# Turning and output products of the second attention in another order over the four 32-partition groups

### What does this kernel compute?

```python
s = jnp.einsum('bihd,bjhd->bhij', k, k) * scale          # strictly below the diagonal
p = e / jnp.where(denom == 0, 1.0, denom)
L = p * beta.transpose(0, 2, 1)[..., None]
A = L + jnp.eye(T, dtype=L.dtype)[None, None]
u = jax.scipy.linalg.solve_triangular(A, v.transpose(0, 2, 1, 3), lower=True)
sc = jnp.einsum('bihd,bjhd->bhij', q, k) * scale          # causal
attn = jax.nn.softmax(sc, axis=-1)
o = jnp.einsum('bhij,bhjd->bihd', attn, u).reshape(B, T, HID)
return o @ Wo
```

### Which lines change?

Three loops of TensorE are put in another order; the products, their operands and their targets stay the same. In `turn_blocks` and `turn_inverse` the loop over the four groups of partitions becomes the inner one. In `attend` the heads go in four sets of four, each set with one head from each group; all first products of a set come ahead of its second ones, and two sets go in each of two steps, where four heads went in each of four steps.

```diff
-        ATTEND = {32 + n: range(4 * n, 4 * n + 4) for n in range(4)}
+
+        FOURS = [range(8 * c + i, 8 * c + 8, 2) for c in range(2) for i in range(2)]
+        ATTEND = {32: FOURS[0:2], 33: FOURS[2:4]}
...
-                    for q in range(P // BLOCK):
-                        rows = slice(BLOCK * q, BLOCK * (q + 1))
-                        for c in range(HB, BLOCK) if part == 0 else ():
-                            pe.matmul(lower_turned[rows, c - HB, :], columns[:, c, :], k.ident[:, BLOCK * q + HB:BLOCK * (q + 1)],
+                    quarters = [slice(BLOCK * q, BLOCK * (q + 1)) for q in range(P // BLOCK)]
+                    for c in range(HB, BLOCK) if part == 0 else ():
+                        for rows in quarters:
+                            pe.matmul(lower_turned[rows, c - HB, :], columns[:, c, :], k.ident[:, rows.start + HB:rows.stop],
                                       start=True, stop=True, skip_group_check=True)
-                        for n, c in enumerate(LEFT[part]):
+                    for n, c in enumerate(LEFT[part]):
+                        for rows in quarters:
                             last = pe.matmul(left_turned[part][rows, n, :], columns[:, c, :], k.ident[:, rows], start=True,
                                              stop=True, skip_group_check=True)
...
-                    for g in range(4):
-                        for r in range(HB):
+                    for r in range(HB):
+                        for g in range(4):
                             last = pe.matmul(inverse_turned[half][BLOCK * g:BLOCK * (g + 1), r, :], rows_of[:, HB * half + r, :],
                                              blocks[:, g, :, :, :], start=True, stop=True, skip_group_check=True)
...
-                    if heads[0] == 0:
+                    if heads[0] == FOURS[0]:
...
-                    for h in heads:
-                        rows = slice(2 * HD * (h % 8 // 2), 2 * HD * (h % 8 // 2 + 1))
-                        at = S * (h // 8)
-                        pe.matmul(k.ps[rows, 7, at:at + S], u_padded(0, h), a[:, h, 0:S], start=h < 8 and h % 2 == 0,
-                                  stop=False, skip_group_check=True)
-                        last = pe.matmul(k.ps[rows, 7, at + P:at + S], u_padded(1, h), a[:, h, S:S + P], start=False,
-                                         stop=True, skip_group_check=True)
-                    if heads[-1] == HN - 1:
+                    for some in heads:
+                        for t in range(TPB):
+                            for h in some:
+                                rows = slice(2 * HD * (h % 8 // 2), 2 * HD * (h % 8 // 2 + 1))
+                                first = S * (h // 8) + P * t
+                                last = pe.matmul(k.ps[rows, 7, first:S * (h // 8 + 1)], u_padded(t, h), a[:, h, S * t:S + P * t],
+                                                 start=h < 8 and h % 2 == 0 and t == 0, stop=t == 1, skip_group_check=True)
+                    if heads[-1] == FOURS[-1]:
                         last.then_inc(o_product, 1)
```

### Where does the old version spend its time?

One profiled execution on the slowest core, in us unless ns is written; L12 is line 12 of the kernel. 1 busy time (PEld: TensorE's weight loads), 2 busy tenths in 40 slices (PEclk: granted clock), 3 DMA queues, 4 the chain that ended last, 5 costly groups with the idle time before them and its releaser, 6 DMA issues. The chain is left out here.

```text
span 1120.3 us, 24515 instructions
## 1 busy us (share of the span) xinstructions
PE 917.9 (82%) x9059; PEld 673.0 (60%) x9059; DVE 643.7 (57%) x1625; ACT 415.4 (37%) x1146; POOL 312.1 (28%) x535
## 2 busy tenths in 40 slices
PE   7898523999999999377868997997988723799997
PEld 4698421666666666265747876876867513455554
DVE  3477576544444443164255474385385666788887
ACT  2443221333333333135564373274240014344544
POOL 0200101445454444234263052062000000244442
PEclk9999755999999999778798898799768565899999
DMA  4000450565555422329251050000000030244441
GB/s 142 6 1 1 148 183 17 132 159 145 146 126 121 102 49 44 81 43 149 67 66 21 3 87 2 2 4 1 3 3 2 3 103 15 85 126 126 126 126 51
DMA packets 65130, 78.92 MB, mean 70 GB/s; under 512 B 20838, under 2 KB 54758, under 8 KB 64774
## 3 DMA queue, kind: packets, MB, share of 16 engines
q1 hardware_dynamic: 56006, 64.83, 22.2%
q0 software_dynamic: 9024, 12.71, 6.6%
HBM read 57.66 MB, written 11.74 MB: 62 GB/s over the span
## 5 line engine op out<-in xcount | busy, mean ns | idle before, releaser
L1615 ACT ACTIVATE a_e<-ps,a_nmax 128x128 f32<-128x128 f32 (+1 forms) x256 | 104.4, 422 | 163.1 <-DVE a_nmax L1661 163.0
L873 PE MATMUL ps<-e_w,e_xgt 128*128 x376 | 159.8, 549 | 1.4 <-ACT e_xgt L924 1.4
L1661 DVE TENSOR_REDUCE a_nmax<-ps 128x2 f32<-128x256 f32 (+1 forms) x128 | 65.2, 551 | 121.3 <-PE ps L1430 119.5
L1928 POOL TENSOR_TENSOR e_wb<-e_staged,one 128x768 bf16<-128x768 f32 x44 | 64.6, 1467 | 132.4 <-PE ps L2020 132.4
L822 POOL DMA_INDIRECT e_total<-e_y,e_ids x47 | 75.8, 1612 | 89.1 <-DMA e_total<-e_y,e_ids 56.2
L873 PEld LDWEIGHTS ps<-e_w,e_xgt 128*128 128x128 f32 x376 | 68.8, 193 | 41.0 <-issue 38.7
L894 PE MATMUL ps<-e_w,e_ht 128*128 x376 | 89.5, 381 | 1.0 <-ACT e_ht L933 0.8
L2067 ACT ACTIVATE e_sg<-ps 128x512 bf16<-128x512 f32 x96 | 57.3, 597 | 76.7 <-PE ps L2037 76.5
L1027 DVE COPY e_id_back<-ps 128x2 f32<-128x2 f32 x47 | 7.5, 159 | 135.8 <-PE ps L852 135.1
L1442 PE MATMUL ps<-ident,a_e 128*128 128x128 f32 x384 | 62.3, 305 | 28.1 <-ACT a_et L1638 27.0
L814 POOL DMA_INDIRECT e_xg<-e_rows,e_ids x47 | 51.2, 1089 | 117.8 <-DVE e_ids L1030 108.0
(11 more groups left out here) (283 smaller groups left out, 1924.5 us busy)
## 6 DMA issues: line engine op xcount, KB each, us to landing
e_staged<-in_e_w SPq DMA_DIRECT2D x48, 384.0 KB, 3.0
a_lt<-a_et SPq DMA_DIRECT2D x54, 128.0 KB, 5.9
e_w<-in_e_gate SPq DMA_DIRECT2D x16, 384.0 KB, 3.7
e_w<-in_e_up SPq DMA_DIRECT2D x16, 384.0 KB, 4.7
e_w<-in_e_down SPq DMA_DIRECT2D x16, 384.0 KB, 5.1
a_lt<-a_dqk SPq DMA_DIRECT2D x18, 128.0 KB, 5.0
x<-in_x SPq DMA_DIRECT2D x1, 1024.0 KB, 8.6
e_w<-in_e_gate SPq DMA_DIRECT2D x16, 64.0 KB, 3.6
```

Source lines behind the costliest of these rows:

```text
L873: last = pe.matmul(k.ps[:, 2 * (b % 2) + m, 0:H0], xgt[:, b % 2, c, :], w[:, bass.ds(expert_of[b] % W0RING, 1), at:at + H0].rearrange("p a ...
L1615: last = act.activation(e[:, at % 2, i, cols], bank[:, cols], ACT.Exp, bias=nmax[:, kind, head + i, t:t + 1], accum_out=den[:, kind, b % 2 ...
L1661: dve.tensor_reduce(nmax[:, kind, head:head + 2, t], pair[:, :, cols], AX.X, ALU.max, negate=True)\
L1928: pool.tensor_tensor(self.w[:, j, :], self.staged[:, j, :], self.k.one[:].broadcast_to([P, WCOLS]), ALU.mult)\
```

### What were the times without the change?

| | |
|---|---|
| median of three runs | 1126.07 us |
| profiled execution, its own time | 1122.08 us |
| its span | 1120.3 us |
| TensorE matmul busy over the span | 917.9 us (82%) |
| VectorE, ScalarE, GpSimd busy | 643.7, 415.4, 312.1 us |
| inverse turning, line 1497 | 1024 instructions, first start 588.2 us, last 866.8 us |
| block turning, line 1478 | 512 instructions, first start 545.6 us, last 810.8 us |
| 540 to 940 us: TensorE busy | 315.27 us |
| 540 to 940 us: VectorE, ScalarE busy | 227.00, 155.86 us |

### What was predicted before the run?

The prediction took TensorE to bound the second attention. Gains of 44 us (blocks), 40 less 5 (inverse) and 15 (outputs) made 94, less 4 for VectorE or ScalarE setting the pace: 1036 us, 1012 to 1068 in 8 cases of 10.

### Did it help?

Faster: a run takes 6.0% less time than it did.

| | before | after |
|---|---|---|
| median | 1126.4 us (4 runs) | 1060.18 us (4 runs, 1055.92 to 1061.57) |
| ratio | | 0.9403, 95% interval 0.9372 to 0.9434 |
| profiled execution, its span | 1122.08 us, 1120.3 us | 1055.92 us, 1054.2 us |
| TensorE (matmul) and VectorE busy over the span | 917.9, 643.7 us | 837.7, 643.6 us |
| mean granted TensorE clock | 0.871 | 0.885 |

The account below looks back on a forecast made before the run.

Parts of the forecast that it names:

- less 4 for steps in which VectorE or ScalarE sets the pace: Second attention: 4 us taken off the 94 us gain for steps where VectorE or ScalarE then sets the pace.
- The order over the groups as the cause: Turning products stay long in one 32-partition group, 54 to 62 ns each; the gap to the solve's 15.5 is order.
- TensorE sets the pace, so most of the time taken out of it leaves the kernel: Second attention: other engines wait for TensorE, VectorE's maxima 5.70 us during one inverse turning, so its savings mostly shorten the span.
- About 16 ns for each turning instruction, taken from the solve's: Both turnings: at the solve's distance of about 16 ns they fall from 117 us to about 33 us.
- Blocks, 44 us on the path: Turning of the diagonal blocks: gain of 4 x 11 us = 44, since nothing else runs then.
- Inverse, 40 us less 5: Turning of the inverses: gain of 8 x 5 = 40 us, less 5 for the last batch, where VectorE inverts meanwhile.
- Outputs, 15 of 25 us: Output products: 45 us falls to about 20; only about 15 of 25 gained, VectorE being busy 6.29 of 8 us.
- The forecast's way to a slower kernel, that strided loads of 128 rows don't overlap between groups: Turnings keep 57 ns and the outputs' packing holds scores up: 1134 us; slower by over 0.3% had chance 0.02.
- That eight heads in one step would hold up the scores: Outputs, part of the slower case: eight heads a step instead of four delay scores once a batch by about 2 us.

### Why was the prediction right, and which terms were mis-sized?

The forecast was 1036 us (1012 to 1068), a gain of 90 us: 44 by turning the diagonal blocks faster, 35 by turning their inverses faster, 15 by the output products, less 4 for steps in which VectorE or ScalarE sets the pace. The kernel took 1060 us and gained 66. The order over the groups as the cause was right; the price of an instruction in the new order was not.

**The main cause.** TensorE's turning products had kept to one 32-partition group for long stretches, at 54 ns from one instruction to the next; going round four groups, they follow each other every 24 to 25 ns. The busy time of the inverse's 1024 instructions fell from 55.6 to 26.1 us, that of the blocks' 1024 from 55.0 to 24.9. With the same products alternating between two groups only, the inverse's stood at 32.8 us and the kernel at 1066.7 us, and with the turnings alone in the new order, the outputs left as they were, it took 1070.9 us. So the turnings' new order brings 52 to 54 of the 66 us. The clock doesn't explain it: TensorE's instructions that the change leaves alone took no less time than before (161.0 us before, 162.6 after, for scores and the turning of exponentials). The Trainium skill, "TensorEngine Tiling (Array Packing)", section "Key Properties", says that different tiles of the array can load weights and multiply in parallel. The traces agree: products to four places overlap, and the distance more than halves.

**TensorE sets the pace, so most of the time taken out of it leaves the kernel: right.** ScalarE's wait for the maxima in this stage fell from 158.0 to 105.6 us with no change of ScalarE's or VectorE's work, and the stage became 62.7 us shorter. TensorE's busy time fell by 80.2 us over the span (917.9 to 837.7), so about four fifths of it came back as time. The forecast had TensorE freed of 109 us (117 - 33 by the turnings, 45 - 20 by the outputs) and 90 of them back, nearly the same share. So its miss of 24 us lies in how much TensorE was freed of.

**About 16 ns for each turning instruction, taken from the solve's: mis-sized, and this is the step that failed.** It came to 24 to 25 ns; both turnings together came to 51.0 us and not 33. The solve's products (32 rows, 16 columns) already went round the groups, at 15.5 ns, and the prediction had put the whole gap between 54 and 15.5 ns down to the order. There was a second difference: the turnings read elements 128 bytes apart. With neighbouring stationary elements in the same new order (such a kernel turns the wrong elements, with the same count and shapes) the inverse's instructions came to 16.4 us, the blocks' to 13.1, and the kernel to 1048.1 us. In the old order, neighbouring stationary elements alone brought the kernel to 1094.8 us, and neighbouring moving elements of the inverse besides to 1076.9 us (one run each). There were rows to see it in before: the turning of the factors (lines 1455 and 1460), already round the groups and with neighbours as stationary elements, had loads of 108 and 113 ns (the middle number of the three) where the inverse's had 151.

```profile
L1455 PEld LDWEIGHTS ps<-ident,a_s_by_quarter x32: 106/108/110, 543.5 to 792.4; 128*32 128x32 f32 x32
```

```profile
L1460 PEld LDWEIGHTS ps<-a_s_by_quarter,ident x128: 106/113/113, 543.5 to 792.7; 128*32 128x32 f32 x128
```

```profile
L1497 PEld LDWEIGHTS ps<-ident,a_inv 128*32 128x32 f32 x1024 | 54.6, 151 | 5.3 <-DVE a_inv L1723 4.6 <-issue 0.7
```

The Trainium skill, "SBUF — State Buffer", section "Door 1: The DMA port swizzle", says that SBUF is read in lines of 16 bytes and that each step to a new line pays a penalty. The runs agree in direction: inside one group an instruction with a stride of 128 bytes took 53 to 54 ns where one with neighbours took 31.

**Blocks, 44 us on the path: mis-sized, 30.9.** A part of the miss is a misreading. The prediction added the busy times of the blocks' two lines (30.9 and 30.5 us) and read 60 and 62 ns an instruction from them. In the first part of a turning the two lines alternate, and the time in which both run was counted twice; together they were busy 55.0 us, 54 ns an instruction. The distance of 24 ns in place of 16 takes another 8.5 us: TensorE was freed of 30.1 us. Of the rest, 1.7 us went to waits that the profile calls "issue" (time for which it shows no reason), in three of the four first parts, and the stretches between first and second part became 2.5 us shorter.

**Inverse, 40 us less 5: mis-sized, 18.9.** TensorE's time for it fell by 29.5 us and not 40, as 25 ns an instruction in place of 16 are 9 us more for 1024 of them, and 2.07 us went to "issue" in the first turning. The rest lies between a batch's first and second half, where VectorE works off the chain of inversion that the second half needs. This stretch became longer by 1.4 us in the first batch, 2.9 in the third and 5.8 in the fourth, and 1.6 us shorter in the second: 8.5 us together, where the forecast had counted 5 for the fourth alone. The cause is shown for the fourth batch alone. There TensorE before the change went on with the projection at once and then waited 4.18 us for the chain (timeline, start us, busy us, what; then the wait):

```profile
853.93 1.99 PE L1570 MATMUL ps<-a_wo,a_ot 128*128 128x256 f32 x8
...
860.11 6.92 PE L1497 MATMUL ps<-ident,a_inv 128*32 128x32 f32 x128 [4.18 <-DVE a_inv L1723]
```

After it, it waited twice:

```profile
797.33 1.02 DVE L1701 COPY a_xtri<-ps 128x512 f32<-128x512 f32 x1
...
797.47 3.46 PE L1573 MATMUL ps<-a_wo,a_ot 128*128 128x256 f32 x8 [5.26 <-DVE a_ot L1789]
798.20 1.20 DVE L1725 TENSOR_TENSOR a_prod<-a_prod,a_inv 128x624 f32<-128x624 f32 x1
799.44 0.81 DVE L1726 TENSOR_REDUCE a_inv<-a_prod 128x48 f32<-128x624 f32 x1
801.03 0.69 DVE L1794 TENSOR_TENSOR x<-ps,x 128x512 f32<-128x512 f32 x1 [0.79 <-PE ps L1573]
801.64 1.45 DVE L1725 TENSOR_TENSOR a_prod<-a_prod,a_inv 128x768 f32<-128x768 f32 x1
803.13 0.95 DVE L1726 TENSOR_REDUCE a_inv<-a_prod 128x48 f32<-128x768 f32 x1
...
804.14 3.25 PE L1500 MATMUL ps<-ident,a_inv 128*32 128x32 f32 x128 [3.21 <-DVE a_inv L1726]
```

TensorE, done sooner with the first half, waited 5.26 us for VectorE's `a_ot` (what the projection reads) and 3.21 us for the chain's last reduction, 4.3 us more than before; the projection between the two took 3.46 us at a mean grant of 0.57, where it had taken 1.99 at 1.00. VectorE had work nearly without a gap: here it sets the pace.

**Outputs, 15 of 25 us: close.** TensorE's time for them fell from 35.0 to 14.1 us, where the forecast had 45 to 20; 12.8 us of these 21 came back by the starts and ends in the timelines, and 10.7 by the medians of the changed kernel and the one with the turnings alone in the new order. VectorE was busy 7.47 of 8 us beside the first batch's outputs. That eight heads in one step would hold up the scores made no difference: with four heads in each of four steps the kernel took 1058.6 us.

**The forecast's way to a slower kernel, that strided loads of 128 rows don't overlap between groups: wrong,** though the stride was the right thing to suspect. With strided loads the distance fell from 54 to 25 ns all the same; with neighbours it falls further, to 13 to 16 ns.

### What carries over to other kernels?

Small products that write 32 partitions each should go round the four places and not finish one place first; here two places already brought most of it. Look at the stride of both operands of a short product before the order is taken for the whole cost: neighbouring stationary elements alone took the kernel from 1125 to 1095 us (one run), the order alone, outputs included, to 1060, both to 1048, so each hides a part of what the other costs. Where instructions of two lines alternate, don't add up the busy times of the lines: take the two together. A unit price may be carried from one group of rows to another only when rows, columns, order and strides of both operands are the same; the mean duration of the weight load beside the product tells strides apart (108 to 135 ns with neighbouring stationary elements in these runs, 150 ns and more with strided ones).

### What did the hardware show that was not expected?

The distance of 55 ns between strided products in one group didn't follow the granted clock of TensorE. Timeline of the kernel before, and the stretch it lies in:

```profile
543.88 1.92 PE L1475 MATMUL ps<-ident,a_dg 128*32 128x16 f32 x31
...
548.59 1.80 PE L1475 MATMUL ps<-ident,a_dg 128*32 128x16 f32 x29
```

```profile
540.00:548.00 8.00, 6.80 (x138) 5.99 (x136) 1.85 (x7) 4.96 (x20) 0.79 (x4) 0.82 0.10 26
548.00:556.00 8.00, 8.00 (x117) 7.38 (x116) 0.65 (x2) 0.00 (x0) 0.00 (x0) 0.50 0.01 2
```

31 instructions in 1.92 us at a mean grant of 0.82 and 29 in 1.80 us at 0.50 (1.2 GHz all through) are 55 ns apart both times, less the 0.2 us tail. The grant fell to 0.50 in the course of this long turning, in which TensorE was busy without a gap in the records. After the change, with the first part of the turning over by 548.3 us, the stretch from 548 to 556 us had 1.00.

The inverse's runs of 128 instructions show the same, and that it goes for strided operands only. The kernel before (strided, one group), then the one in the old order with neighbours in both operands (stretch, us, busy us and count of TensorE, clock, DMA share, GB/s):

```profile
588.21:595.16 6.95, 6.95 (x128) 0.75 0.66 79
...
669.78:676.78 7.00, 6.99 (x128) 1.00 0.01 3
860.11:867.03 6.92, 6.92 (x128) 0.58 0.01 2
```

```profile
581.84:587.35 5.51, 5.50 (x128) 0.67 0.68 81
652.79:656.73 3.94, 3.94 (x128) 1.00 0.09 15
...
815.68:821.73 6.05, 6.05 (x128) 0.56 0.01 3
```

With the stride the run takes 6.9 to 7.0 us at any of these grants; with neighbours it takes 3.94 us at 1.00 and half as much again near 0.56. Strided and round four groups it didn't follow the clock either (3.14 us at 1.00, 3.21 at 0.50).

When the products come faster, TensorE runs into waits that the profile calls "issue". With neighbouring stationary elements on top of the new order, the first run of the blocks looked like this (timeline of that kernel):

```profile
543.72 1.23 PE L1477 MATMUL ps<-ident,a_dg 128*32 128x16 f32 x124
...
544.81 0.28 PE L1481 MATMUL ps<-ident,a_dg 128*32 128x32 f32 x10
547.48 0.51 PE L1481 MATMUL ps<-ident,a_dg 128*32 128x32 f32 x36 [2.38 <-issue]
```

124 instructions in 1.23 us are 8 ns apart, and then TensorE stood for 2.38 us; such gaps of 0.9 to 2.4 us came in the blocks' first run of every batch. From 544 to 550 us the only DMA packets of the core were two of the instruction queue, 0.03 MB together, one just before the gap and one after it. In the changed kernel, in the first inverse turning, the gap was 2.07 us while transfers kept the DMA engines busy, and no packet of the instruction queue fell in it. Whether TensorE waited for its instructions there was not tested, and the cause stays open; the gaps take back a part of what faster products bring.
